# Attention-bank copies moved from ScalarE to VectorE, with new orders in each step and new filler places

### What is the reference?

```python
def step(t, p):
    skv, sq, sow, sob, ckv, cq, cow, cob, w1, b1, w2, b2, pg, pb = p
    tn = _ln(t, norm_g, norm_b)
    t = _mha(tn, tn, skv, sq, sow, sob, tgt_mask) + t
    tn = _ln(t, norm_g, norm_b)
    t = _mha(src, tn, ckv, cq, cow, cob, src_mask) + t
    tn = _ln(t, pg, pb)
    t = t + (jax.nn.relu(tn @ w1 + b1) @ w2 + b2)
    return (t, None)

def _mha(s, t, kv_w, q_w, o_w, o_b, mask):
    ...
    scores = jnp.einsum('bhqd,bhkd->bhqk', q, k) * D ** (-0.5)
    scores = jnp.where(mask[:, None] == 0, jnp.float32(-1000000000.0), scores)
    attn = jax.nn.softmax(scores, axis=-1)
    o = jnp.einsum('bhqk,bhkd->bhqd', attn, v)
    ...
    return o @ o_w + o_b
```

### Which lines change?

The copy `attT <- att` becomes a VectorE `tensor_copy` in place of a ScalarE activation, still once per two steps and before the same reader. The calls of a step are put in another order on ScalarE, VectorE and GpSimd; TensorE's order within a step stays. The table PLAN puts many of the 42 fillers of a layer into other steps; the last layer's table and the places of the networks' context products are derived from PLAN and shift with it.

```diff
--- before.py
+++ after.py
@@ -61,15 +61,15 @@
 
 STEP_RANGE = range(CUT, CUT + STEPS)
 PLAN = {
-    10: ("norm_self", 2, 0), 11: ("v", 1, 2), 12: ("v", 1, 3), 13: ("v", 2, 1), 15: ("norm_self", 3, 0),
-    16: ("v", 2, 0), 17: ("fold_q", 0, 0), 18: ("v", 2, 2), 19: ("v", 2, 3), 20: ("v", 3, 2),
-    21: ("norm_cross", 0, 0), 22: ("v", 3, 0), 23: ("fold_q", 0, 1), 24: ("v", 3, 1), 26: ("norm_cross", 1, 0),
-    27: ("v", 3, 3), 31: ("fold_o", 0, 0), 32: ("fold_o", 0, 1), 37: ("norm_cross", 3, 0), 42: ("norm_cross", 2, 0),
-    45: ("norm_mlp", 0, 0), 46: ("mlp_up", 0, 0), 47: ("mlp_up", 0, 1), 48: ("mlp_down", 0, 0),
-    50: ("norm_self", 0, 0), 51: ("v", 0, 1), 52: ("norm_mlp", 1, 0), 53: ("mlp_up", 1, 0), 54: ("v", 0, 2),
-    55: ("mlp_up", 1, 1), 56: ("mlp_down", 1, 0), 57: ("v", 0, 3), 58: ("norm_self", 1, 0), 59: ("v", 1, 0),
-    60: ("norm_mlp", 2, 0), 61: ("mlp_up", 2, 0), 62: ("v", 0, 0), 63: ("mlp_up", 2, 1), 64: ("mlp_down", 2, 0),
-    67: ("v", 1, 1), 69: ("norm_mlp", 3, 0), 70: ("mlp_up", 3, 0), 71: ("mlp_up", 3, 1), 72: ("mlp_down", 3, 0),
+    10: ("norm_self", 2, 0), 11: ("v", 1, 2), 12: ("v", 1, 3), 13: ("v", 2, 1), 14: ("v", 2, 3), 15: ("fold_q", 0, 0),
+    16: ("v", 2, 0), 17: ("norm_self", 3, 0), 18: ("v", 2, 2), 19: ("norm_cross", 0, 0), 20: ("v", 3, 0),
+    21: ("v", 3, 3), 22: ("v", 3, 1), 23: ("fold_q", 0, 1), 26: ("v", 3, 2), 28: ("norm_cross", 2, 0),
+    30: ("norm_cross", 1, 0), 31: ("fold_o", 0, 1), 32: ("fold_o", 0, 0), 36: ("norm_cross", 3, 0),
+    44: ("norm_mlp", 0, 0), 45: ("mlp_up", 0, 0), 47: ("mlp_up", 0, 1), 48: ("mlp_down", 0, 0),
+    50: ("norm_self", 0, 0), 51: ("v", 0, 0), 52: ("norm_mlp", 1, 0), 53: ("mlp_up", 1, 0), 55: ("mlp_up", 1, 1),
+    56: ("mlp_down", 1, 0), 57: ("v", 0, 3), 58: ("v", 0, 1), 59: ("norm_self", 1, 0), 60: ("v", 0, 2),
+    61: ("norm_mlp", 2, 0), 62: ("v", 1, 0), 63: ("mlp_up", 2, 0), 64: ("mlp_up", 2, 1), 65: ("mlp_down", 2, 0),
+    68: ("norm_mlp", 3, 0), 69: ("mlp_up", 3, 0), 70: ("v", 1, 1), 71: ("mlp_up", 3, 1), 72: ("mlp_down", 3, 0),
 }
 assert set(PLAN) <= set(STEP_RANGE)
 
@@ -782,11 +782,6 @@
                 act.wait_ge(turned_ready, (seg.pair(s) + 1) * 2)
                 nc.scalar.activation(probsT_half(seg.pair(s), 1), whole_half(1), ACT.Copy).then_inc(turned_taken[1], 1)
 
-            def take_atts(seg, s):
-
-                act.wait_ge(att_ready, seg.pair(s) // 2 + 1)
-                nc.scalar.activation(flat(attT[:, :, :]), att[:, :], ACT.Copy).then_inc(att_taken, 1)
-
             def take_q(seg, s, bank=q_ps):
 
                 act.wait_ge(q_ready, seg.pair(s) + 1)
@@ -857,10 +852,9 @@
                     heads = not (final and s >= STEPS - 1)
                     held = not (final and s >= STEPS) and not (warm and s == STEPS)
                     asked = not (final and s >= STEPS - LEAD)
-                    attended = not (final and s > DONE) and not (warm and s < STEPS + 4)
                     if first_of_two(s):
-                        if attended:
-                            take_atts(seg, s - 4)
+                        if held:
+                            exps(seg, s, 1)
                         if had:
                             take_turned(seg, s - 1)
                         if asked:
@@ -868,18 +862,15 @@
                         evict(seg, s)
                         if heads:
                             exps(seg, s + 1, 0)
+                            exps(seg, s + 1, 1)
                     else:
-                        if held:
-                            exps(seg, s, 1)
                         if had:
                             take_turned(seg, s - 1)
+                        if asked:
+                            take_q(seg, s + LEAD)
+                        evict(seg, s)
                         if heads:
                             exps(seg, s + 1, 0)
-                        evict(seg, s)
-                        if asked:
-                            take_q(seg, s + LEAD)
-                        if heads:
-                            exps(seg, s + 1, 1)
                     for e in behind(s) if final else []:
                         stage(*e)
 
@@ -920,6 +911,11 @@
 
         @block.vector
         def _(dve):
+            def take_atts(seg, s):
+
+                dve.wait_ge(att_ready, seg.pair(s) // 2 + 1)
+                nc.vector.tensor_copy(flat(attT[:, :, :]), att[:, :]).then_inc(att_taken, 1)
+
             def shift(seg, s, j):
 
                 layer_s = s % STEPS
@@ -1131,39 +1127,43 @@
                     heads = not (final and s >= STEPS - 1)
                     held = not (final and s >= STEPS) and not (warm and s == STEPS)
                     asked = not (final and s >= STEPS - LEAD)
+                    attended = not (final and s > DONE) and not (warm and s < STEPS + 4)
                     if first_of_two(s):
+                        if warm:
+                            warm_up(s)
                         if held:
                             invert(seg, s, 0)
+                        if attended:
+                            take_atts(seg, s - 4)
+                        if had:
+                            take_turned(seg, s - 1)
+                        if held:
                             invert(seg, s, 1)
+                        if heads:
+                            shift(seg, s + 1, 0)
+                            shift(seg, s + 1, 1)
+                        evict(seg, s)
+                        sum_up(seg, s)
+                        rows_moments(seg, s)
+                        if heads:
+                            invert(seg, s + 1, 0)
+                        if asked:
+                            take_q(seg, s + LEAD)
+                        rows_normal(seg, s)
+                        rows_variance(seg, s)
+                        if heads:
+                            invert(seg, s + 1, 1)
+                    else:
+                        if heads:
+                            shift(seg, s + 1, 0)
+                        if warm:
+                            warm_up(s)
+                        sum_up(seg, s)
                         if had:
                             take_turned(seg, s - 1)
                         if heads:
-                            shift(seg, s + 1, 0)
                             shift(seg, s + 1, 1)
-                        rows_normal(seg, s)
                         evict(seg, s)
-                        if asked:
-                            take_q(seg, s + LEAD)
-                        sum_up(seg, s)
-                        if heads:
-                            invert(seg, s + 1, 0)
-                        rows_moments(seg, s)
-                        rows_variance(seg, s)
-                        if heads:
-                            invert(seg, s + 1, 1)
-                        if warm:
-                            warm_up(s)
-                    else:
-                        if heads:
-                            shift(seg, s + 1, 0)
-                        sum_up(seg, s)
-                        if heads:
-                            shift(seg, s + 1, 1)
-                        if had:
-                            take_turned(seg, s - 1)
-                        evict(seg, s)
-                        if warm:
-                            warm_up(s)
                         rows_normal(seg, s)
                         rows_moments(seg, s)
                         rows_variance(seg, s)
@@ -1344,21 +1344,21 @@
                     if first_of_two(s):
                         if held:
                             scale_probs(seg, s, 0)
-                            scale_probs(seg, s, 1)
                         if s in seg.residual_at:
                             add_bias(seg, seg.residual_at[s])
+                        if held:
+                            scale_probs(seg, s, 1)
                         split_rows(seg, s)
-                        split_weights(seg, s)
                         if heads:
                             scale_probs(seg, s + 1, 0)
+                            scale_probs(seg, s + 1, 1)
                         roots(seg, s)
-                        if heads:
-                            scale_probs(seg, s + 1, 1)
+                        split_weights(seg, s)
                     else:
                         if s in seg.residual_at:
                             add_bias(seg, seg.residual_at[s])
+                        split_weights(seg, s)
                         roots(seg, s)
-                        split_weights(seg, s)
                         split_rows(seg, s)
                     for e in behind(s) if final else []:
                         stage(*e)
```

### What did one profiled run look like?

How to read it: one execution, slowest core, us unless ns; L and a number is a source line. 1 busy time by engine, 2 the same in 40 slices (tenths; PEclk the granted TensorE clock), 3 DMA queues, 4 the chain that set the end, 5 groups by cost and what they waited for, 6 DMA issues and landing times. The chain is left out here.

```text
span 1713.3 us, 51506 instructions
## 1 busy us (share of the span) xinstructions
PE 1640.8 (96%) x18680; PEld 1329.6 (78%) x18680; DVE 1361.4 (79%) x5447; ACT 1313.5 (77%) x4347; POOL 1005.3 (59%) x2083
## 2 busy tenths in 40 slices
PE   5999999999999999999999999999999999999975
PEld 4787787888778878777888787878778788877764
DVE  7988878888877888788788888888878888876643
ACT  5778877778887778887777887777887777787743
POOL 4556765556765556676556676555776555555522
PEclk9999999999999999999999999999999999999987
DMA  7100200100200010100010020010020000000000
GB/s 184 46 2 2 53 2 2 54 2 2 53 2 2 16 40 2 49 6 2 2 54 2 7 47 2 2 54 2 2 52 2 2 17 2 2 2 2 2 1 13
DMA packets 53769, 33.93 MB, mean 20 GB/s; under 512 B 21648, under 2 KB 50192, under 8 KB 53520
## 3 DMA queue, kind: packets, MB, share of 16 engines
q1 hardware_dynamic: 53520, 30.64, 6.7%
HBM read 30.11 MB, written 0.52 MB: 18 GB/s over the span
## 5 line engine op out<-in xcount | busy, mean ns | idle before, releaser
L1232 POOL TENSOR_SCALAR probs<-probs,row_inv 128x256 f32<-128x256 f32 x1536 | 713.2, 483 | 562.7 <-DVE row_inv L940 561.5
L775 ACT ACTIVATE probs<-scores,min_u 128x256 f32<-128x256 f32 x1536 | 713.1, 479 | 166.9 <-DVE min_u L930 166.2
L775 ACT ACTIVATION_READ_ACCUMULATOR probs<-scores,min_u 128x1 f32 x1536 | 323.3, 210 | 0.0
L930 DVE CUSTOM_DVE_ANT_0 scores<-scores,neg_self 128x256 f32<-128x256 f32 x768 | 302.4, 456 | 21.9 <-PE scores L497 16.6
L930 DVE CUSTOM_DVE_ANT_0 scores<-scores,neg_cross 128x256 f32<-128x256 f32 x768 | 302.5, 456 | 13.1 <-PE scores L497 10.3
L537 PEld LDWEIGHTS turned<-ident,probs 64*128 64x128 f32 x6144 | 224.7, 138 | 110.4 <-issue 84.5
L794 ACT ACTIVATE q_hi<-q_ps 128x512 fp32r<-128x512 f32 (+1 forms) x382 | 187.6, 491 | 125.9 <-PE q_ps L522 124.7
L537 PE MATMUL turned<-ident,probs 64*128 64x64 f32 x6144 | 274.8, 229 | 9.7 <-DVE v L973 3.9
L945 DVE COPY probsT<-turned 128x512 f32<-128x512 f32 x384 | 262.1, 682 | 13.9 <-PE turned L537 13.3
L783 ACT ACTIVATE probsT<-turned 128x512 f32<-128x512 f32 x384 | 237.6, 619 | 26.2 <-PE turned L537 24.2
L951 DVE TENSOR_TENSOR q_lo<-q_ps,q_hi 128x512 fp32r<-128x512 f32 (+1 forms) x382 | 210.7, 552 | 56.8 <-ACT q_hi L794 55.5
(11 more groups left out here) (206 smaller groups left out, 3276.7 us busy)
## 6 DMA issues: line engine op xcount, KB each, us to landing
w_qkv<-in_sa_kv SPq DMA_DIRECT2D x12, 512.0 KB, 6.5
w_qkv<-in_sa_q SPq DMA_DIRECT2D x6, 512.0 KB, 4.9
w_o<-in_sa_ow SPq DMA_DIRECT2D x6, 512.0 KB, 4.1
cw<-in_ca_qT SPq DMA_DIRECT2D x6, 512.0 KB, 6.0
cw<-in_ca_ow SPq DMA_DIRECT2D x6, 512.0 KB, 6.8
cw<-in_ca_kvT SPq DMA_DIRECT2D x24, 128.0 KB, 4.8
w_up<-in_ff_w SPq DMA_DIRECT2D x6, 256.0 KB, 2.8
w_down<-in_ff_w SPq DMA_DIRECT2D x6, 256.0 KB, 3.2
```

The costliest lines, as they stand in the source:

```text
L775: e = nc.scalar.activation(probs[:, slot, r, :], scores[:, score_bank(s, j), r, :], ACT.Exp, bias=min_u[:, slot, r:r + 1], scale=-1.0, acc ...
L930: d = nc.vector.tensor_tensor_reduce(out=scores[:, score_bank(s, j), r, :], in0=scores[:, score_bank(s, j), r, :], in1=neg_cross[:, b, :] ...
L1232: g = nc.gpsimd.tensor_scalar(probs[:, slot, r, :], probs[:, slot, r, :], row_inv[:, slot, r:r + 1], 1.0, ALU.mult, ALU.mult)
```

### How fast was the old version?

| what | value |
|---|---|
| time, median of 3 runs | 1715.57 us (1714.91 to 1716.54) |
| the profiled execution | 1715.1 us, span of the instructions 1713.3 us |
| PE busy | 1640.8 us, 96% of the span |
| DVE busy | 1361.4 us, 79% |
| ACT busy | 1313.5 us, 77% |
| POOL busy | 1005.3 us, 59% |
| granted TensorE clock, mean | 0.989 of full speed |

### Faster or slower?

The edit cost 0.84% of the run time.

The changed kernel takes 1730.19 us (median of 4 runs, 1728.70 to 1732.22) against 1716.05 us for the kernel before (median of 4 as well): slower, by a ratio of 1.0084 (95% interval 1.0068 to 1.0100), some 14 us. The profiled execution took 1729.05 us with a span of 1727.3 us, 14.0 us above the span before. These are lines of the page after: the busy times, then the groups of the copies, of the transposes and of the scores (output <- inputs, count | busy, mean ns | idle time before, and what ended it).

What follows compares the result with a forecast made beforehand. The prediction took TensorE to bound the kernel: 1715.6 us, less 7 for shorter waits of the scores, plus 2.5 for VectorE's in-order waits, gives 1711 us, range 1695 to 1730.

Steps and rivals of the forecast that it cites:

- TensorE is the bound and its work stays: Where the change acts: TensorE, busy 260.81 us of a 265 us layer, bounds; new orders recover at most 4.2 us a layer.
- Moving the copy costs nothing directly, since neither engine sets the end; VectorE's waits take 2 to 3 us: Copy: 118.9 us off ScalarE, 131 us onto VectorE, no direct effect; VectorE's in-order waits cost TensorE 2 to 3 us.
- Orders and fillers give about 7 us back from the scores' waits for exponentials: Even steps, scores waiting for exponentials: a third to a half of 19 us idle time comes back, about 7 us.
- ScalarE's relief: The copy's move takes 118.9 us off ScalarE; as ScalarE does not set the end, no direct gain.
- The strongest way to be slower, VectorE becoming the limit in self-attention, at 1738 us: Self-attention's 33 us stretches: VectorE overruns by about 1.3 us each, 23 us in all, about 1738 us; chance of slower 0.32.

### Why the prediction missed

**The main cause.** The copy of the attention bank costs by the time that it takes in VectorE's list. Moved alone it made the kernel 14.0 us slower (1730.47 us, ratio 1.0084), as much as the whole change (1.0084). Moved in the same way but cut from 512 to 64 columns it cost nothing measurable (1716.80 us, ratio 1.0009, interval 0.9999 to 1.0018), and the same cut took the whole change from 1730.19 to 1718.66 us (ratio 1.0084 to 1.0012), so within the change too the copy's time is most of the loss. That the copy alone and the change have the same total is in part chance: a steady layer (layers 2 to 5) grew by 2.3 us with the copy alone and by 1.3 us with the change, which lost more at its start and its end.

VectorE works its list in order. In an even step with a value filler (a projection of the values that the table PLAN puts into that step) the shifts and then the value copy stand behind the attention copy, and TensorE can't start the next transposes until the value copy has emptied their bank. In the changed kernel's step 20 of the third layer, the value copy began 0.70 us after its product had ended, where it used to begin 0.04 us after, and TensorE waited 0.63 us. With the copy moved alone TensorE waited 8.2 us more for value copies in the whole kernel and 8.0 us more for exponentials, which follow the shifts; with the short copy the two waits were back at 5.3 and 18.1 us, from 12.1 and 25.5. A late hand-off of the copied bank is not the cause: the weight loads of the output product waited 1.3 us for it before and 0.2 us with the copy moved alone.

The Trainium skill, PSUM — Partial Sum Buffer, section Engine vs sequencer instructions, says that the queues of ScalarE, VectorE and GpSimd are strictly first in, first out. The timeline of that step agrees: the value copy began 0.70 us after its product had ended, right behind the last shift.

Point by point:

- *TensorE is the bound and its work stays.* Right: busy 1640.8 us before and 1641.7 after, so 13.1 us of the 14.0 us are idle time of TensorE.
- *Moving the copy costs nothing directly, since neither engine sets the end; VectorE's waits take 2 to 3 us.* This is the step that failed. The term was named with its cause, VectorE's in-order list, but sized at 2.5 us where the copy alone measured 14.0 us. The sizing went by averages: VectorE at some 240 of 265 us seemed to leave room, and the layer indeed shows it busy for 234 us. But much of its idle time lies in other steps. In step 20 of the third layer VectorE was busy for all of the 3.96 us already before, and the transposes began 0.15 us after its value copy, no more than the hand-off takes where they wait for it (0.14 us). So the change's added copy of 0.68 us passed on to TensorE almost whole, 0.63 us. In step 18, where VectorE had idled 0.44 us before, the copy moved alone brought no wait. The loss is the sum over the steps with too little room.
- *Orders and fillers give about 7 us back from the scores' waits for exponentials.* Missed in the change: those waits of TensorE went only from 17.5 to 16.3 us. The new fillers alone do shorten them, to 13.3 us, and make the kernel 5.4 us faster (ratio 0.9972, 0.9961 to 0.9983), but taking them out of the change left it as slow as it was (1.0082 against 1.0084). The new orders with the copy measured the same as the copy alone (1.0082 against 1.0084), so nothing here shows a gain of theirs.
- *ScalarE's relief.* Nothing was forecast from it, and rightly: with the short copy ScalarE has 118.9 us less to do and VectorE only 40.5 us more, and the time is that of before. In the change its idle time before the exponentials fell from 166.9 to 35.4 us, and that before the query copies rose from 125.9 to 295.9: it waits for TensorE now.
- *The strongest way to be slower, VectorE becoming the limit in self-attention, at 1738 us.* The right engine with the wrong reckoning. It asked whether the work of a 33 us stretch fits into it, and it does (30.2 us busy). The loss comes from single steps, and from cross-attention too: with the copy moved alone a steady layer is 1.6 us longer in its self half and 0.7 us in its cross half.

The Trainium skill, Perfetto Trace Analysis, section Identifying the Most-Contended Engine, takes the occupancy of VectorE as a fair measure of how near it is to its limit. The rows of the changed kernel give VectorE 84% of the span and 88% of a steady layer by that measure, so there was room on average; step 20 shows that room over a layer is no slack in a step.

What stays open is why the gain of the new fillers does not show in the total. Added to the copy and the new orders they shorten layers 1 to 5 by 5.5 us together, and layer 6 and what follows it take some 4 us of that back. With the short copy the change's steady layers are 0.8 us quicker than before, and the start and the end give it back, the end by 2.5 us. In the end TensorE has 326 matmuls with the new fillers and 320 with the old ones, and the granted clock there is 0.80 before, 0.79 in the change and 0.83 with the fillers alone; no run tells the one from the other. That the transposed rows of the last norm wait longer there for VectorE (3.65 us against 2.55) does not explain it: with the copy moved alone they wait 3.63 us, and the end is 0.2 us longer than before. What the copy would cost on ScalarE at another place of its new list was not tried either: at the head of the even steps it stopped ScalarE for 90.5 us and made the kernel 1.0183 times as long.

### What carries over to other kernels?

Before moving work to an engine that is not the bottleneck, read one period of its list in the timeline, not its busy share: find the item that the bottleneck waits for, and how long the engine idles ahead of it in that period. Here VectorE idled for 17% of the layer and for none of the tightest step that was read, so a copy of 0.68 us had no room there. A gap of 0.15 us between that item's end and the start of what needs it was no slack: it was as long where the bottleneck waited. And take one half of a bundled change at a time: this one held new filler places worth 5.4 us by themselves, which did not show in its total.

### What was not expected of the hardware?

The same 128x512 copy out of a bank took VectorE 681 ns and ScalarE 619 ns, and cut to 64 columns it took VectorE 204 ns: an eighth of the columns took three tenths of the time.
